# A two-layer image kernel: which engine normalises x for the recurrence, and in which diagonals

**Trace summary.** How to read it: one execution, slowest core, us unless ns; L and a number is a source line. 1 busy time by engine, 2 the same in 40 slices (tenths; PEclk the granted TensorE clock), 3 DMA queues, 4 the chain that set the end, 5 groups by cost and what they waited for, 6 DMA issues and landing times.

```text
span 2279.3 us, 52220 instructions
## 1 busy us (share of the span) xinstructions
PE 1853.6 (81%) x20315; PEld 1357.7 (60%) x20315; DVE 1913.7 (84%) x5255; ACT 1062.7 (47%) x2249; POOL 599.6 (26%) x954
## 2 busy tenths in 40 slices
PE   6998859996555544789998888999898888899876
PEld 3443324442111112678987787877788777799875
DVE  4879757886878877788889999999999999988886
ACT  2755636676000001555554555544454555555554
POOL 3434323342111111222223222122222222222221
PEclk9999979998877776799999999999999999999995
DMA  7666555662798893333242222221222222221221
GB/s 301 253 232 253 217 198 208 248 237 92 261 350 302 306 350 64 30 46 59 49 75 55 57 61 66 66 68 28 67 63 59 58 54 53 47 63 41 45 31 12
DMA packets 331270, 292.10 MB, mean 128 GB/s; under 512 B 267280, under 2 KB 304400, under 8 KB 325392
## 3 DMA queue, kind: packets, MB, share of 16 engines
q1 hardware_dynamic: 329296, 263.62, 38.3%
q10 hardware_dynamic: 1728, 25.17, 2.6%
HBM read 187.63 MB, written 92.28 MB: 123 GB/s over the span
## 4 chain that ended last, share of the span: by engine, by line
DVE 47%; ACT 7%; PE 3%; issue 3%; DMA 0%; POOL 0%; SPq 0%; POOLq 0%; ACTq 0%
DVE h_split L1056 9%; DVE kept L1015 7%; DVE cell L1033 7%; DVE h L1043 7%; ACT tanh_c L992 7%; DVE h_split L1047 6%; DVE kept_sum L1020 5%; DVE new L1026 5%; PE gates_ps L922 3%; DVE hsum L1066 3%; ACT gates L984 1%; PE gates_ps L929 0%; DMA x<-skewed_last 0%; SPq L870 0%; POOL xhat L900 0%
## 5 line engine op out<-in xcount | busy, mean ns | idle before, releaser
L922 PE MATMUL gates_ps<-h_split,gate_w_split 128*128 128x28 f16 (+46 forms) x7422 | 455.3, 210 | 108.5 <-DVE h_split L1047 102.9
L922 PE MATMUL gates_ps<-x_split,gate_w_split 128*128 128x26 f16 (+48 forms) x7350 | 533.7, 224 | 2.1 <-DVE x_split L999 2.1
L912 POOL TENSOR_TENSOR x<-x,h 128x36 f32<-128x36 f32 (+31 forms) x490 | 238.9, 488 | 1020.2 <-DVE h L1043 1020.2
L236 PE MATMUL conv_ps<-x_in,toep 128*128 128x512 f32 x1024 | 468.1, 612 | 21.8 <-POOL x_in L211 21.8
L922 PEld LDWEIGHTS gates_ps<-x_split,gate_w_split 128*128 128x128 f16 x7350 | 464.5, 99 | 10.4 <-DVE x_split L999 2.2
L922 PEld LDWEIGHTS gates_ps<-h_split,gate_w_split 128*128 128x128 f16 x7422 | 368.3, 98 | 155.8 <-DVE h_split L1047 132.8
L992 ACT ACTIVATE tanh_c<-cell 128x36 f32<-128x36 f32 (+31 forms) x490 | 155.0, 316 | 621.3 <-DVE cell L1033 619.0
L984 ACT ACTIVATE gates<-gates_ps,ps_scale 128x144 f32<-128x144 f32 (+31 forms) x490 | 338.8, 691 | 41.2 <-PE gates_ps L922 39.8
L236 PEld LDWEIGHTS conv_ps<-x_in,toep 128*128 128x128 f32 x1024 | 194.0, 194 | 248.0 <-issue 225.6
L922 PE MATMUL gates_ps<-hsum,gate_w_split 128*128 128x154 f16 (+60 forms) x2169 | 224.4, 249 | 64.6 <-DVE hsum L1066 64.3
L571 PE MATMUL y_ps<-h_in,w_plain 128*128 128x512 f32 x256 | 167.8, 765 | 129.0 <-POOL h_in L600 58.9
(11 more groups left out here) (100 smaller groups left out, 1967.9 us busy)
## 6 DMA issues: line engine op xcount, KB each, us to landing
x_in<-x_tiles SPq DMA_DIRECT2D x32, 2312.0 KB, 8.8
conv_scratch<-soft SPq DMA_DIRECT2D x32, 1024.0 KB, 6.0
h_in<-conv_scratch SPq DMA_DIRECT2D x64, 512.0 KB, 3.7
xr_in<-x_res SPq DMA_DIRECT2D x64, 512.0 KB, 4.4
toep<-toeplitz SPq DMA_DIRECT2D x32, 512.0 KB, 9.9
x_scratch<-skewed ACTq DMA_DIRECT2D x8, 2048.0 KB, 17.3
x_scratch<-skewed_last ACTq DMA_DIRECT2D x4, 2048.0 KB, 18.0
x<-x_scratch SPq DMA_DIRECT2D x3, 512.0 KB, 6.0
```

The source lines that it names most:

```text
L236: mm = pe.matmul(conv_ps[m % CONV_RING][:, bb * TILES:(bb + 2) * TILES], toep[g % SLOTS][:, c, right, :], rhs, start=(right == 0), stop=(r ...
L912: pool.tensor_tensor(x, x, h[d % 2][:, b0:b1, 1 + i0:1 + i0 + n], ALU.add).then_inc(out_added, 1)
L922: return pe.matmul(gate_ps[g], w_split[:, w_half, part, GATES.index(g), :], rhs, start=start, stop=stop, skip_group_check=True)
```

**Starting point.**

| | before |
|---|---|
| median of three runs | 2285.28 us |
| profiled execution: its time, its span | 2281.12 us, 2279.3 us |
| mean granted TensorE clock (share of full speed) | 0.923 |
| TensorE busy | 1853.6 us (81%) |
| VectorE busy | 1913.7 us (84%) |
| ScalarE busy | 1062.7 us (47%) |
| GpSimd busy | 599.6 us (26%) |
| chain of waits: VectorE, ScalarE, TensorE | 47%, 7%, 3% of the span |

**Task.**

```python
# per place, from the place above (u) and the place to the left (l); xn = group norm of x
f0 = sigmoid(xn @ wf0 + bf0 + h_u @ uf0)
f1 = sigmoid(xn @ wf1 + bf1 + h_l @ uf1)
hsum = h_u + h_l
i = sigmoid(xn @ wi + bi + hsum @ ui)
o = sigmoid(xn @ wo + bo + hsum @ uo)
cp = tanh(xn @ wc + bc + hsum @ uc)
c = f0 * c_u + f1 * c_l + i * cp
h = o * tanh(c)
out = x + h
```

**Modification.** GpSimd's `normalise` goes; ScalarE has one of the same name for one image of a block. It is called for the four images in diagonals 1 to 4 of the block before, in the step of the first two images, between the rounding of x and the tanh of the cell. Block 0 is normalised image by image ahead of the first step. ScalarE forms scale * x + bias, so stage 2 multiplies the negative mean by the reciprocal deviation at its end.

```diff
@@ stage 2, GpSimd
             pool.tensor_tensor(ln[:, 1, :], var_eps[:], minus_half[:], ALU.pow).then_inc(ln_ready, 1)
             pool.wait_ge(ln_ready, 1)
+            pool.tensor_tensor(ln[:, 0, :], ln[:, 0, :], ln[:, 1, :], ALU.mult).then_inc(ln_ready, 1)
+            pool.wait_ge(ln_ready, 2)
@@
-NORM_ROW = 3
+NORM_ROW = 1
@@ stage 3, GpSimd
-            def normalise(blk):
-                d0, rows = blocks[blk]
-                c0, c1 = span(blk)
-                pool.wait_ge(x2_loaded[blk % X2_SLOTS], 16 * B * (blk // X2_SLOTS + 1))
-                if blk >= 2:
-                    pool.wait_ge(x_lo_ready, last_step_of[(blk - 1) * ROWS - 1] + 1)
-                for b in range(B):
-                    op = pool.tensor_scalar(xhat[blk % 2][:, 0:rows, b, c0:c1], x2[blk % X2_SLOTS][:, 0:rows, b, c0:c1],
-                                            ln[:, 0, b:b + 1], ln[:, 1, b:b + 1], ALU.add, ALU.mult)
-                op.then_inc(xhat_ready, 1)
-            normalise(0)
             for k, (d, b0, b1) in enumerate(steps):
                 blk, row = divmod(d, ROWS)
                 i0, n = diagonal(d)
-                if row == NORM_ROW and b0 == 0 and blk + 1 < len(blocks):
-                    normalise(blk + 1)
@@ stage 3, ScalarE
+            def normalise(blk, b):
+                d0, rows = blocks[blk]
+                c0, c1 = span(blk)
+                act.wait_ge(x2_loaded[blk % X2_SLOTS], 16 * B * (blk // X2_SLOTS + 1))
+                if blk >= 2:
+                    act.wait_ge(x_lo_ready, last_step_of[(blk - 1) * ROWS - 1] + 1)
+                act.activation(xhat[blk % 2][:, 0:rows, b, c0:c1], x2[blk % X2_SLOTS][:, 0:rows, b, c0:c1], ACT.Identity,
+                               bias=ln[:, 0, b:b + 1], scale=ln[:, 1, b:b + 1]).then_inc(xhat_ready, 1)
             def x_high(k):
-                act.wait_ge(xhat_ready, steps[k][0] // ROWS + 1)
+                act.wait_ge(xhat_ready, B * (steps[k][0] // ROWS + 1))
                 act.copy(x_half(k, 0), x_row(k)).then_inc(x_hi_ready, 1)
...
+            for b in range(B):
+                normalise(0, b)
...
                 if k + AHEAD < len(steps):
                     x_high(k + AHEAD)
+                blk, row = divmod(d, ROWS)
+                if b0 == 0 and 0 <= row - NORM_ROW < B and blk + 1 < len(blocks):
+                    normalise(blk + 1, row - NORM_ROW)
                 act.wait_ge(cell_done, C_STEP * k + C_CELL)
```

**Predicted.** The prediction took a chain mostly filled by VectorE, with ScalarE's tanh in every half-diagonal step, to bound the recurrence. Sum: 2285 + 130 (wait) - 62 (VectorE's relief) = 2353 us, range 2315 to 2388.

**Effect.** Slower: a run takes 3.7% more time than it did.

| | before | after |
|---|---|---|
| median | 2284.55 us (4 runs, 2278.32 to 2285.35) | 2366.81 us (4 runs, 2363.14 to 2370.6) |
| ratio to before, 95% interval | | 1.0366 (1.0342 to 1.0391) |
| span of the profiled execution | 2279.3 us | 2364.6 us |
| mean granted TensorE clock | 0.923 | 0.903 |
| VectorE busy | 1913.7 us (84%) | 1864.5 us (79%) |

The kernel became 82 us slower.

A forecast was written before the change was run, and what follows sets the result against it.

The forecast's parts named there:

- What bounds the recurrence: Recurrence: a chain VectorE mostly fills, 47% of the span, with ScalarE's tanh in every half-diagonal step; GpSimd's normalising slows VectorE.
- The gain: VectorE relieved of GpSimd's normalising: about 2 us for each of 31 blocks, about 62 us removed.
- that wide block: Wide block: two half-steps take 11.04 instead of 8.14 us beside a 6.35 us normalisation, a loss of 2.90 us.
- that narrow one: Narrow block with 2.46 us of normalising: by the wide block's ratio, VectorE loses about 1.1 us.
- The wait: ScalarE, diagonal 1, ahead of tanh: stands for the next block's late x, mean 4.3 us over 30 blocks, 130 us.
- the narrow block that was costed ahead: Narrow block, tanh's new place at 945.25: ScalarE would stand about 6 us, plus some 0.4 us for one image.
- The work fits: ScalarE before the tanh: the normalising itself fits its idle time in most widths; no time added in the sum.

**Why the prediction was right in direction and range, and what it missed.**

The main cause of the 82 us: the change put the wait for the next block's x into ScalarE's order, ahead of the tanh that every step needs, at a point where the transfer has not landed in 30 of the 32 blocks (a block is eight diagonals, a half-step one diagonal of two images). That wait alone, added to the kernel before, made it 107 us slower; with a third slot for x, which removes the wait and leaves all of ScalarE's new work, the changed kernel took 2228.81 us instead of 2366.81.

- **What bounds the recurrence.** The prediction said that VectorE and ScalarE's tanh make a chain, and that GpSimd's normalising slows VectorE beside it. This held: with the wait gone the move gains 55.8 us, and a third slot for x without the move gained nothing that could be measured (2281.67 us, against 2284.6 without it). The rows of before show how. These are all the operations of VectorE that are longer than usual while GpSimd normalises for 6.35 us:

```profile
1621.37 1.18 DVE L1026 TENSOR_TENSOR new<-gates,cand 128x248 f32<-128x248 f32 x1
...
1622.91 1.15 DVE L1033 TENSOR_TENSOR cell<-kept_sum,new 128x248 f32<-128x248 f32 x1
...
1624.54 1.04 DVE L1043 TENSOR_TENSOR h<-gates,tanh_c 128x248 f32<-128x248 f32 x1 [0.15 <-ACT tanh_c L992]
1625.62 1.12 DVE L1047 TENSOR_SCALAR h_split<-h 128x248 f16<-128x248 f32 x1
```

  They take 0.41, 0.42, 0.42 and 0.29 us in the steps before, so they lose 2.95 us together, as much as the two half-steps lost (2.90 us). One operation of VectorE is held for each of GpSimd's four, and those in between run at their usual length. The Trainium skill (SBUF — State Buffer, Who interferes with whom) says that VectorE and GpSimd share a pair of ports which one instruction holds to its end while the other stands still, for a VectorE operation with two inputs in SBUF or in a two-port mode. The trace agrees in that the four held operations are of these kinds and each ends 0.15 to 0.26 us after one of GpSimd's four has ended. It does not agree in that four others with two inputs in SBUF, which start in the same 6.35 us, are not held: the kept parts, 496 elements wide, took their usual 0.66 us.
- **The gain.** Forecast at 62 us from two blocks, by the ratio of VectorE's loss to GpSimd's time: 2.9 us in a wide block, 1.1 us in a narrow one. Measured 55.8 us. The traces show 3.0 us in that wide block and only 0.3 us in that narrow one. Of the 57.5 us that they show in all, 50.4 lie in diagonal 3, where GpSimd normalised. Another 7.0 us lie in diagonal 4, 6.6 of them in ten blocks where TensorE's granted clock was 0.50 for a part of it in the kernel before and not after; the forecast had no such term.
- **The wait.** Forecast: some 6 us and 0.4 us more for one image in narrow blocks, 7 in the middle widths, 1 to 2 in the widest, 4.3 in the mean of 30 blocks, 130 us in all. The half-step that holds the wait is 120.3 us longer in all than before, 4.0 us in the mean. In the narrow block that was costed ahead it was 6.6 us longer (h waited 6.74 us where 0.19 us is usual), in the block of 65 to 72 places 6.7 us, in the two widest 2.7 and 1.6 us. But these are blocks in which the diagonals grow, or the widest. The first 15 of the 30 blocks lost 75.0 us, the last 15, where the diagonals shrink, 45.4 us, and the block of 71 to 64 places there 4.3 us. The forecast did not tell the two sides apart, so it is in part luck that its mean of 4.3 us lies near 4.0. Why the second side waits less was not looked at.
- **The work fits.** The prediction said that an image fits into ScalarE's idle time before the tanh in most widths. With the third slot VectorE waited for the tanh 81.4 us, against 80.0 before: it fits where no wait stands ahead of it. Behind a wait it does not hide: with the wait alone the same half-steps were 100.0 us longer, not 120.3.
- **The step that was missing.** The sum had no term for what follows a wait. The three half-steps behind it are 22.4 us longer in all: the two traces give 120.3 + 22.4 - 57.5 = 85.2 us, where the prediction had 130 - 62 = 68. Its terms for the wait and for the gain were 9.7 and 4.5 us too large, so the forecast of 2353 us was only 14 us low partly because the missing 22.4 us and the oversized wait offset each other. The kernel after shows why in a middle block. TensorE stands while ScalarE waits, and starts again slowly (the kernel after, timeline):

```profile
1230.73 1.15 PE L909 MATMUL gates_ps<-x_split,gate_w_split 128*128 128x150 f16 x15
1235.52 0.97 ACT L965 ACTIVATE xhat<-x,ln 128x704 f32<-128x704 f32 x1 [6.19 <-DMA x<-skewed_last]
...
1237.39 0.93 PE L909 MATMUL gates_ps<-h_split,gate_w_split 128*128 128x150 f16 x6 [5.50 <-DVE h_split L1050]
...
1240.09 2.08 PE L909 MATMUL gates_ps<-x_split,gate_w_split 128*128 128x150 f16 x15
...
1243.75 0.76 ACT L984 ACTIVATE gates<-gates_ps,ps_scale 128x600 f32<-128x600 f32 x1 [1.27 <-PE gates_ps L909]
1243.95 1.15 PE L909 MATMUL gates_ps<-x_split,gate_w_split 128*128 128x152 f16 x15
1244.55 0.47 DVE L1018 TENSOR_TENSOR kept<-gates,cell 128x300 f32<-128x300 f32 x1 [0.94 <-ACT gates L984]
```

  The same 15 products take 2.08 us behind the pause and 1.15 us ahead of it and later; ScalarE then waits 1.27 us for TensorE and VectorE 0.94 us for ScalarE. The granted clock (the column behind GpSimd's busy time) in stretches before, just behind and well behind the pause:

```profile
1225.00:1230.00 5.00, 4.37 (x60) 3.61 (x58) 4.49 (x17) 3.01 (x8) 1.03 (x2) 1.00 0.81 147
1237.50:1242.50 5.00, 4.83 (x39) 4.41 (x39) 4.53 (x16) 3.22 (x8) 0.68 (x2) 0.50 0.15 30
1244.00:1256.00 12.00, 11.07 (x154) 9.97 (x152) 10.38 (x36) 8.81 (x20) 1.98 (x4) 1.00 0.14 30
```

  It falls from 1.00 to 0.50, the lower of its two levels (1.2 of 2.4 GHz), behind 5.50 us in which TensorE did nothing, and returns. The Trainium skill (TensorE: Matmul & The Clock Gate, HAM oscillation — how this bites in real kernels) describes matmuls that start at half rate behind each wait for a transfer; the trace agrees behind 27 of the 30 waits, where the granted clock was 0.50 for part of the next three half-steps. In the other three blocks (diagonals 128 to 135 and 152 to 167) it stayed at 1.00, and these half-steps were no longer than before: all of the 22.4 us lie in the 27. The narrowest of the 27 lost nothing, and the outermost of them had the lower clock in the kernel before as well. That the clock alone makes the 22.4 us is read from the traces and was not tried apart.
- **Not the same in all widths.** The widest blocks gain more and wait less: from the last h of diagonal 127 to that of diagonal 135 the kernel after took 66.1 us against 67.5 before. In diagonals 72 to 79, of 73 to 80 places, it was 53.6 against 49.4 us.

**What to carry to other kernels.**

Work that is moved to an engine brings its waits along: before it is put ahead of something that every step needs, compare when its input lands with when it would run, in the narrowest steps and not only in the widest. Here two diagonals later, or one more buffer, turned a loss of 82 us into a gain of 53 to 56 us. A wait that idles TensorE can cost more than its own length: here the three half-steps behind the waits took 22.4 us more.

**What the runs showed of the hardware that was not expected.**

- GpSimd's instructions hold single operations of VectorE rather than slowing all: four were held for four, each 0.62 to 0.83 us longer than usual, while others that started in the same 6.35 us, among them one with two inputs and 496 elements at its usual 0.66 us, were not.
- With TensorE's pauses behind the waits, up to 6.9 us long, its mean granted clock was 0.903, where the kernel before had 0.923. Without the pauses and without GpSimd's normalising (the changed kernel with three slots) it was 0.928, and there the clock stayed at 1.00 from 952 to 2180 us.
- With a wait in the middle of a chain the loss is nearly all in one place: between the first h and the last, outside the four half-steps from the wait on, the changed kernel with two slots and that with three differ by 0.2 us in all.
